# Selective scan: the inputs of two states in one product of 256 columns, over three PSUM banks

**Profile.** One profiled execution on the slowest core, in us unless ns is written; L12 is line 12 of the kernel. 1 busy time (PEld: TensorE's weight loads), 2 busy tenths in 40 slices (PEclk: granted clock), 3 DMA queues, 4 the chain that ended last, 5 costly groups with the idle time before them and its releaser, 6 DMA issues.

```text
span 2361.9 us, 38397 instructions
## 1 busy us (share of the span) xinstructions
PE 2001.9 (85%) x13457; PEld 1445.2 (61%) x13457; DVE 1547.3 (66%) x4059; ACT 1150.6 (49%) x2563; POOL 989.3 (42%) x1470
## 2 busy tenths in 40 slices
PE   5999957899994699965678899589999999997991
PEld 4888844566652456542256577368788787774670
DVE  4876657456668455656586779578888888765333
ACT  2357647334437434327475657155555655552330
POOL 3248751112113212210033446366766767764445
PEclk9999978999985799975689999899999999998996
DMA  7124430000000210010000000411111111135543
GB/s 263 45 70 140 152 120 1 1 2 2 2 30 0 103 53 2 2 38 1 0 1 1 1 1 1 158 41 41 49 51 45 41 41 46 46 98 168 122 135 105
DMA packets 57694, 130.97 MB, mean 55 GB/s; under 512 B 6656, under 2 KB 23552, under 8 KB 55520
## 3 DMA queue, kind: packets, MB, share of 16 engines
q1 hardware_dynamic: 52656, 115.80, 14.4%
q0 software_dynamic: 4560, 12.46, 2.5%
q10 hardware_dynamic: 288, 0.26, 0.0%
HBM read 100.31 MB, written 26.08 MB: 54 GB/s over the span
## 4 chain that ended last, share of the span: by engine, by line
PE 49%; DVE 9%; ACT 6%; issue 3%; POOL 2%; DMA 1%; SPq 0%; POOLq 0%; another core or an unknown queue 0%; DVEq 0%; ACTq 0%
PE ps L2716 4%; PE ps L2370 4%; PE ps L2738 3%; PE ps L2762 3%; PE ps L3170 3%; PE ps L2770 2%; PE ps L2707 2%; PE ps L2698 2%; PE ps L2699 2%; PE ps L2390 2%; PE ps L1112 2%; PE ps L2726 2%; PE ps L1072 2%; PE ps L2779 1%; PE ps L1139 1%
## 5 line engine op out<-in xcount | busy, mean ns | idle before, releaser
L3026 POOL TENSOR_TENSOR K<-K 128x512 f32<-128x512 f32 x128 | 145.1, 1134 | 146.4 <-DVE K L2823 146.3
L2422 DVE TENSOR_TENSOR_SCAN W<-W,ps 128x512 f32<-128x512 f32 x128 | 153.9, 1214 | 57.8 <-PE ps L2370 27.9
L1305 ACT ACTIVATE K<-ps 128x768 f32<-128x768 f32 (+1 forms) x128 | 110.5, 864 | 152.8 <-PE ps L1112 151.3
L2370 PEld LDWEIGHTS ps<-K 128*128 128x128 f32 x1024 | 135.3, 198 | 78.9 <-issue 44.4
L2287 POOL TENSOR_TENSOR W<-W,K 128x512 f32<-128x512 f32 x64 | 95.4, 1491 | 208.2 <-PE ps L2393 95.4
L2966 ACT ACTIVATE K<-ps,K 128x256 f32<-128x256 f32 x128 | 60.6, 474 | 213.3 <-DVE K L2807 213.3
L2370 PE MATMUL ps<-K 128*128 128x128 f32 x1024 | 142.1, 284 | 23.2 <-DVE W L2422 22.9
L237 POOL TENSOR_SCALAR Z<-Z 128x1 f32<-128x1 f32 x80 | 19.0, 237 | 326.9 <-DVE Z L232 326.9
L2818 DVE TENSOR_SCALAR K<-ps,K 128x128 f32<-128x128 f32 x384 | 130.9, 404 | 27.5 <-POOL K L3043 27.1
L1350 POOL CAST K<-K 128x8 bf16<-128x8 f32 x64 | 15.0, 234 | 290.5 <-issue 156.5
L2716 PE MATMUL ps<-K 128*128 128x256 f32 x512 | 131.8, 380 | 0.7 <-ACT K L2985 0.7
(11 more groups left out here) (527 smaller groups left out, 5802.5 us busy)
## 6 DMA issues: line engine op xcount, KB each, us to landing
W<-split_weights SPq DMA_DIRECT2D x32, 768.0 KB, 4.4
split_weights<-W SPq DMA_DIRECT2D x40, 384.0 KB, 2.6
W<-in_m SPq DMA_DIRECT2D x32, 256.0 KB, 4.3
results<-K SPq DMA_DIRECT2D x63, 128.0 KB
W<-split_weights SPq DMA_DIRECT2D x1, 5376.0 KB, 16.8
W<-in_wproj SPq DMA_DIRECT2D x16, 256.0 KB, 3.0
W<-in_m SPq DMA_DIRECT2D x32, 128.0 KB, 5.0
W<-split_weights SPq DMA_DIRECT2D x1, 3072.0 KB, 20.9
```

The lines of the kernel that those rows point to most:

```text
L1305: e.activation(to, made, ACT.Exp, scale=self.SCALE).then_inc(*self.up("exp"))
L2370: m = e.matmul(ps[1 + 2 * (n % 2)][:, b * 128:(b + 1) * 128], self.dtuT[h][:, i, b * 128:(b + 1) * 128], self.diag[s % 4][:, b * 128:(b + ...
L2422: e.tensor_tensor_scan(self.st[i % 3], self.a[i % 3], ps[1 + 2 * (i % 2)][:, :], 0.0, ALU.mult, ALU.add).then_inc(*sig.up("m scan"))
L3026: e.tensor_tensor(Pv, Pv, st[:, 4:6].unsqueeze(2).to_broadcast([128, 2, 256]), ALU.mult).then_inc(*sig.up("x scaled"))
```

**Timings so far.**

- time, median of 3 (lowest to highest): 2360.46 us (2355.11 to 2363.13)
- span of the profiled execution: 2361.9 us
- first and last scan input (line 2370): 1188.5 and 1485.2 us
- PE busy over the span: 2001.9 us (85%)
- DVE busy: 1547.3 us (66%)
- ACT busy: 1150.6 us (49%)
- POOL busy: 989.3 us (42%)

**Task.**

```python
def _L3_attn_ref(x, W_in, conv_w, conv_b, W_x, W_dt, b_dt, A_log, D, W_out):
    d, S, R = conv_b.shape[0], A_log.shape[1], W_dt.shape[0]
    xp, z = jnp.split(x @ W_in, 2, axis=-1)
    ...                                   # depthwise convolution of three taps
    xc = jax.nn.silu(xc)
    x_dbl = xc @ W_x
    dt_in, Bm, Cm = x_dbl[..., :R], x_dbl[..., R:R + S], x_dbl[..., R + S:]
    dt = jax.nn.softplus(dt_in @ W_dt + b_dt)
    A = -jnp.exp(A_log)

    def step(h, ins):
        u_t, dt_t, B_t, C_t = ins
        dA = jnp.exp(dt_t[:, :, None] * A)
        h = dA * h + dt_t[:, :, None] * B_t[:, None, :] * u_t[:, :, None]
        y_t = jnp.einsum('bds,bs->bd', h, C_t)
        return (h, y_t)
    ...
    y = jnp.swapaxes(yT, 0, 1) + xc * D
    return (y * jax.nn.silu(z)) @ W_out
```

**Change tried.** The inputs of a pair of items (states `s` and `s+1` of one block) come from one set of four products with 256 columns. Their right side is a diagonal in which the columns of the two states alternate, so that the results of the two states alternate along the row as well, and each scan reads every second element of 1,024 in two neighbouring banks. The first half of a pair's result goes to bank 1 or 3 by turns, the second always to bank 2. The rows of C move from bank 2 to bank 0, into one order of use with the projections. The columns of B, which were 16 products of 16 columns, are turned from the rows of B by four transposes; ScalarE copies those rows out of PSUM first. ScalarE does several evictions one step earlier, and the diagonals and rows of C at the beginning of a step.

```diff
-        self.xp, self.Crow, self.diag, self.diagD = a.ring(2, 2, 258), a.ring(4, 512), a.ring(4, 512), a.new(4, 128)
+        self.xp, self.Crow, self.diag, self.diagD = a.ring(2, 2, 258), a.ring(4, 512), a.ring(2, 4, 256), a.new(4, 128)
...
-        order = front[0] + front[1] + [(kind, h, j) for h in range(2) for kind in ("z", "out") for j in range(4)]
...
+        at = {0: 0, 1: 1, 2: 2, 3: 3, 7: 4, 8: 5, 9: 6, 10: 7, 11: 8, 12: 9, 13: 10, 15: 11, 16: 12, 17: 13, 18: 14}
+        order = list(front[0])
+        for n in range(self.FIRST, self.LAST):
+            if n > self.FRONT[0][1][-1]:
+                order += [front[1][at[ph]] for h, ph in self.during(self.FRONT, n) if h and ph in at]
+                order += [("z", h, ph) for h, ph in self.during(self.GATES, n) if ph < 4]
+                order += [("out", h, ph // 2) for h, ph in self.during(self.BACK, n) if ph % 2 == 0]
+            if n in self.spread_at:
+                if n > 0:
+                    order.append(("spread", *self.spread_at[n]))
+        self.number = {use: n for n, use in enumerate(order)}
...
+    def made(self, n):
+        m, j = divmod(n, 2)
+        first = 512 + 512 * (m % 2)
+        return self.g.PS[:, first:first + 1024].rearrange("p (t j) -> p j t", j=2)[:, j, :]
...
+    def pe_inputs(self, t, m, part):
+        sig, (h, s, i) = self.sig, self.items[2 * m]
+        t.wait_ge(sig["m kept"], self.number["turn", h, i] + 1)
+        t.wait_ge(sig["m diagonal"], 16 * h + s + 2)
+        t.wait_ge(sig["m scan"], 2 * m if part else 2 * m - 2)
+        if part:
+            t.wait_ge(sig["m spread"], 2)
+        bank = self.ps[2 if part else 1 + 2 * (m % 2)]
+        for c in range(2):
+            b = 2 * (part ^ (m % 2)) + c
+            o = t.e.matmul(bank[:, c * 256:(c + 1) * 256], self.dtuT[h][:, i, b * 128:(b + 1) * 128],
+                           self.diag[s // 2 % 2][:, b, :], start=True, stop=True)
+        if part:
+            o.then_inc(*sig.up("m bu", 2))
...
# TensorE
                 elif ph == 9:
                     u = self.number["columns", h, 0]
                     self.free(t, u)
+                    t.wait_ge(sig["m kept"], self.number["rows", h, 1] + 1)
                     for b in range(4):
-                        for i in range(4):
-                            m = e.matmul(self.bank(u)[:, b * 16:(b + 1) * 16], self.xc[h][:, i, b * 128:(b + 1) * 128],
-                                         Wx[:, i, 128:144], start=i == 0, stop=i == 3)
+                        m = e.transpose(self.bank(u)[:, b * 16:(b + 1) * 16], self.tmp[4][0:16, b * 128:(b + 1) * 128],
+                                        g.C[0:16, 0:16])
...
-            if 0 <= n < self.N:
-                h, s, i = self.items[n]
-                t.wait_ge(sig["m kept"], self.number["turn", h, i] + 1)
-                t.wait_ge(sig["m diagonal"], 16 * h + s + 1)
-                t.wait_ge(sig["m scan"], n - 1)
-                for b in range(4):
-                    m = e.matmul(ps[1 + 2 * (n % 2)][:, b * 128:(b + 1) * 128],
-                                 self.dtuT[h][:, i, b * 128:(b + 1) * 128], self.diag[s % 4][:, b * 128:(b + 1) * 128],
-                                 start=True, stop=True)
-                m.then_inc(*sig.up("m bu"))
+            if 0 <= n < self.N and n % 2 == 0:
+                self.pe_inputs(t, n // 2, 0)
             if n in self.spread_at:
                 h, s = self.spread_at[n]
                 t.wait_ge(sig["m rows split"], h + 1)
                 t.wait_ge(sig["m selector"], 1)
-                t.wait_ge(sig["m spread"], 16 * h + s)
-                e.matmul(ps[2][:, :], self.sel[0:96, 16 + s:17 + s].to_broadcast([96, 128]), self.bc[h][0:96, :], start=True,
-                         stop=True).then_inc(*sig.up("m rows"))
+                if n > 0:
+                    self.free(t, self.number["spread", h, s])
+                else:
+                    t.wait_ge(sig["m spread"], s)
+                e.matmul(ps[0 if n > 0 else 2][:, :], self.sel[0:96, 16 + s:17 + s].to_broadcast([96, 128]), self.bc[h][0:96, :],
+                         start=True, stop=True).then_inc(*sig.up("m made" if n > 0 else "m rows"))
+            if 0 <= n < self.N and n % 2:
+                self.pe_inputs(t, n // 2, 1)
...
# VectorE
-                e.tensor_tensor_scan(self.st[i % 3], self.a[i % 3], ps[1 + 2 * (i % 2)][:, :], 0.0, ALU.mult,
+                e.tensor_tensor_scan(self.st[i % 3], self.a[i % 3], self.made(i), 0.0, ALU.mult,
                                      ALU.add).then_inc(*sig.up("m scan"))
...
# ScalarE; the x, rows, columns, dt and z evictions move to the step of their products
         for n in range(self.FIRST, self.LAST):
+            if n - 1 in self.spread_at:
+                self.spread(a, n - 1, *self.spread_at[n - 1])
...
-                if 1 <= ph < 5:
-                    i = ph - 1
+                if ph < 4:
+                    i = ph
...
+                elif ph == 8:
+                    u = self.number["rows", h, 1]
+                    a.wait_ge(sig["m made"], u + 1)
+                    a.wait_ge(sig["m kept"], u)
+                    a.wait_ge(sig["m rows split"], h)
+                    e.activation(self.tmp[4][0:96, :], self.bank(u)[0:96, :], ACT.Copy).then_inc(*sig.up("m kept"))
...
+    def spread(self, a, n, h, s):
+        g, sig, ps, e = self.g, self.sig, self.ps, a.e
+        r, end = 16 * h + s, 16 * h + s - 4
+        a.wait_ge(sig["m kept"], self.number["columns", h, 0] + 1)
+        if r >= 4:
+            a.wait_ge(sig["m bu"], self.last(*divmod(end // 2 * 2 + 1, 16)) + 1)
+        for b in range(4):
+            m = e.activation(self.diag[s // 2 % 2][:, b, :].rearrange("p (n j) -> p j n", j=2)[:, s % 2, :], g.ident, ACT.Copy, scale=self.BT[h][:, b, s:s + 1])
+        m.then_inc(*sig.up("m diagonal"))
+        if r >= 4:
+            self.read(a, self.last(*divmod(end, 16)) + 1)
+        if n > 0:
+            u = self.number["spread", h, s]
+            a.wait_ge(sig["m made"], u + 1)
+            a.wait_ge(sig["m kept"], u)
+            e.activation(self.Crow[s % 4], ps[0][:, :], ACT.Copy).then_inc(*sig.up("m kept"))
+        else:
+            a.wait_ge(sig["m rows"], r + 1)
+            e.activation(self.Crow[s % 4], ps[2][:, :], ACT.Copy).then_inc(*sig.up("m spread"))
```

More of the change, by code:

```diff
@@ L2259, in __init__ @@
                  + [("dt", h, j) for j in range(4)] + [("turn", h, j) for j in range(4)] for h in range(2)]
-        order = front[0] + front[1] + [(kind, h, j) for h in range(2) for kind in ("z", "out") for j in range(4)]
-        self.number, self.alone = {use: n for n, use in enumerate(order)}, len(front[0])
         self.spread_at = {-4: (0, 0), -2: (0, 1), 61: (1, 0), 63: (1, 1)}
@@ L2266, in __init__ @@
                 self.spread_at[n + 1] = (h, m // 8 * 2 + 2 + m % 8 // 3)
+        self.alone = len(front[0])
+        at = {0: 0, 1: 1, 2: 2, 3: 3, 7: 4, 8: 5, 9: 6, 10: 7, 11: 8, 12: 9, 13: 10, 15: 11, 16: 12, 17: 13, 18: 14}
[9 more added lines that the diff above has]
+        self.number = {use: n for n, use in enumerate(order)}
     def during(self, pieces, n):
@@ L2284, in read_item @@
         eng.wait_ge(sig["m scan"], i + 1)
-        eng.wait_ge(sig["m spread"], 16 * h + s + 1)
+        self.crow_made(eng, h, s)
         eng.wait_ge(sig["m total"], i - 4)
@@ L2291, in free, with crow_made @@
         t.wait_ge(self.sig["m kept"], u - 1 if u < self.alone else u)
+    def made(self, n):
+        m, j = divmod(n, 2)
+        first = 512 + 512 * (m % 2)
+        return self.g.PS[:, first:first + 1024].rearrange("p (t j) -> p j t", j=2)[:, j, :]
+    def crow_made(self, eng, h, s):
+        if ("spread", h, s) in self.number:
+            eng.wait_ge(self.sig["m kept"], self.number["spread", h, s] + 1)
+        else:
+            eng.wait_ge(self.sig["m spread"], 2 if h == 0 else 0)
+    def pe_inputs(self, t, m, part):
[12 more added lines that the diff above has]
+            o.then_inc(*sig.up("m bu", 2))
     def last(self, h, s, i=3):
@@ L2445, in split_rows @@
         sig, e, bc, r = self.sig, v.e, self.bc[h], self.tmp[4]
[L2446 to L2450, removed]
+        v.wait_ge(sig["m kept"], self.number["rows", h, 1] + 1)
+        v.step(e.tensor_copy(bc[0:96, :], r[0:96, :]).then_inc(v.own, 1))
         for p0 in (32, 64):
             v.wait_ge(v.own, v.n)
-            v.step(e.tensor_tensor(r[p0:p0 + 32, :], b[p0:p0 + 32, :], bc[p0:p0 + 32, :], ALU.subtract).then_inc(v.own, 1))
+            v.step(e.tensor_tensor(r[p0:p0 + 32, :], r[p0:p0 + 32, :], bc[p0:p0 + 32, :], ALU.subtract).then_inc(v.own, 1))
             v.wait_ge(v.own, v.n)
[L2455 to L2460, removed]
+            v.step(e.tensor_copy(bc[p0:p0 + 32, :], r[p0:p0 + 32, :]).then_inc(v.own, 1))
+        v.wait_ge(v.own, v.n)
         v.step(e.tensor_tensor(r[64:96, :], r[64:96, :], bc[64:96, :], ALU.subtract).then_inc(v.own, 1))
@@ L2511, in act @@
```

(16 more changed lines are left out.)

**Outcome.** Run time went up by 0.67%.

The changed kernel takes 2374.79 us (2366.44 to 2381.98, 9 runs) against 2360.46 us: a ratio of 1.0067, 95% interval 1.0051 to 1.0084, so 12 to 20 us slower. Its profiled execution spans 2380.2 us, 18.3 more than that of before.

A forecast was written before the change was run, and what follows sets the result against it. The prediction took both TensorE and VectorE to bound the scan's end. Its terms, 7 + 9 - 4 - 5 = 7 us faster than 2360.46, gave 2353 us, range 2333 to 2374.

The forecast's parts named there:

- the middle bank: Second half of each pair's input waits for both scans before: about 3.5 us against 3.36, some 4 us lost over 30 pairs.
- the wide product over three banks: Input products of the scan: 9 us of gain in loaded stretches, less some 4 us lost at the one middle bank.
- The saving on TensorE: Input products of the scan: about 0.5 us saved on 64 pairs, 31 us in all, returned only where TensorE alone bounds.
- C's rows in bank 0: Bank shared with the projections, TensorE waiting in order for ScalarE's eviction: about 5 us lost.
- The 9 us in the loaded stretches: Where projections and gates load TensorE, 1330 to 1430 us, and beside the first projections: 9 us of gain.
- The handover: Between two pairs' scans: a gap of 0.86 us plus some 0.2 of handover, partly filled by VectorE's read.
- B's columns: In the chain they cost 4.27 and 5.91 us; four turns and one more eviction should leave about 7 us of gain.
- The rival that the prediction named: Bank 0 stalls the middle bank's product 1 us at some 28 spreads, gap 0.3 us more a pair: near 2380; slower, 0.27.

**Why the prediction was wrong.**

**The main cause.** The change lost its time to the one PSUM bank that every pair of items shares. Each pair's second half goes to the same bank 2 (the middle bank), and its products start only when both scans of the pair before have ended; so scan, product and scan follow one another, and VectorE stands idle meanwhile. With one more bank for the inputs, so that no product waits for the pair just before, the kernel took 2356.94 us (ratio to the kernel before 0.9992, 0.9972 to 1.0013) instead of 2374.79 (1.0067); in the traces the stage, from its first projection to its last output product, fell from 377.2 to 356.1 us, by 21 us. From item 60 to 124, where TensorE's granted clock was 1.00 in all three traces, the kernel before took 125.9 us, the changed one 135.8 and the one with the fourth bank 123.1. That run frees the bank by adding two channel blocks' sums into one, so it leaves out their separate outputs; the same joining with the middle bank kept left the last items where they were (57.9 us). The other suspect, bank 0, which C's rows now share with the projections, is worth less: with a bank of their own for C's rows in the changed kernel it took 2372.57 us (1.0053, 1.0029 to 1.0077).

In terms of the prediction's sum, the step that failed is the wide product over three banks: 9 us of gain less 4 for the middle bank, so 5 us gained. With all the rest as in the changed kernel, the old products (four of 128 columns for each item) gave a stage of 362.5 us and the wide ones 377.2: 14.7 us lost in the traces, about 10 by the ratios of whole executions (1.0024 and 1.0067).

The Trainium skill ("PSUM — Partial Sum Buffer", section "PSUM bank collisions raise a hardware error") says that PSUM is to be guarded by bank and group of partitions, not by address. By that rule the second half could not start early in columns of bank 2 that a scan still in this bank had left behind. After every other pair it would not have to wait for the scan's end: the scans of those pairs read bank 2 first and end in bank 3, but the kernel waits for whole scans. No run here shows what an earlier start would give.

**The saving on TensorE was priced too high.** The prediction took four products of 256 columns for 0.5 us a pair cheaper than eight of 128, 31 us in all, by setting the busy time of the old products (2.22 us a pair) against 1.73 us for eight records of the new shape. Both stream 1,024 columns a pair; only weight loads and instructions are halved. The two are not one measure. The busy time counts each record to its modelled end and so takes in the overlap with the products behind it; the chain counts from end to end. In busy time the new products took 2.18 us a pair (139.6 us over 64), hardly less than 2.22. In one measure, the chain of waits of the kernel before, where TensorE ran on without a gap, has one item at 0.89 us:

```profile
1451.32 0.89 PE ps L2370 x8
1452.21 0.86 PE ps L2390 x2
1453.07 0.89 PE ps L2370 x8
```

With the fourth bank, in a stretch of the same kind, half a pair takes:

```profile
1449.46 0.86 PE ps L2327 x4
1450.32 0.86 PE ps L2426 x2
1451.18 0.86 PE ps L2327 x4
```

Streaming, that is 0.03 us an item, or 4 us over 128. The busy time of all input products fell from 142.1 to 139.6 us. The most that the wide products showed, with the fourth bank, was 6.4 us of the stage (362.5 to 356.1 us, against the old products with C's rows in bank 0 as well). That is not the wide product's alone: the old products had two input banks and waited for a scan once in each 13.42 us of the chain, whereas with four banks the chain from 1428 to 1456 us holds TensorE's products only. No run gives the old products four banks, so the two effects are not separated.

**The 9 us in the loaded stretches did not come.** The prediction expected the wide products to gain where projections and gates load TensorE, and the middle bank to cost only in about 30 undisturbed pairs, beside which nothing else runs. The wait is on every pair. Items 60 to 92, with the gates and the output product, went from 72.5 to 77.9 us at the full clock; with the fourth bank they took 73.8, so the middle bank is 4.1 of that. Items 24 to 60 went from 88.5 to 99.8 us, but there the granted clock fell as well, from 0.98 to 0.89 on average; TensorE had stood idle there for up to 6.25 us at a time.

**The handover was priced too low.** The prediction put the gap between two pairs' scans at 1.06 us and a pair at about 3.5 us. The gap is 1.28 us. The 0.86 us that it took for the product is the spacing in a stream, from end to end; what VectorE waits for is the time from the first record's start to the last one's end. That is 1.03 us in a stream of the changed kernel and 1.13 us behind the wait:

```profile
1458.47 1.13 PE L2327 MATMUL ps<-K 128*128 128x256 f32 x4 [0.76 <-DVE W L2458]
1460.29 1.03 PE L2327 MATMUL ps<-K 128*128 128x256 f32 x4
```

The other 0.15 us is the signal there and back, for which 0.2 had been allowed. A pair takes 3.61 us against 3.34 in the kernel before (53.5 us over 16 pairs). That makes 4.4 us in the 16 undisturbed pairs alone, where the prediction gave 4 us to 30.

**Two terms came out near their forecast, in one trace each.** B's columns from transposes, with ScalarE's new order, shortened the stage by 6.3 us where 7 was forecast for B's columns; timed alone the two were not told from no change (0.9984, 0.9959 to 1.0009). C's rows in bank 0 were to cost 5 us: they cost 7.9 in the trace with the old products and 3.7 with the wide ones, where the next product waits 3.82 us for a scan in place of the wait at bank 0. The clock clouds both: over the stage it was 0.93 before, 0.94 with the first of these changes alone and 0.92 with both, which may be worth some 4 and 7 us of the two differences (an estimate: 0.01 and 0.02 of a stage of about 360 us).

Taken one after the other, the steps of the stage are -6.3 us for columns and order, +7.9 for bank 0 and +14.7 for the wide products in three banks, +16.3 in all (360.9 to 377.2). By the ratios of whole executions they are about -4, +9 and +10 us, each uncertain by 6 to 8. The rival that the prediction named, stalls at bank 0 with a longer gap, had both causes right, but not their sizes: it gave bank 0 28 us (28 stalls of 1 us) and the gap 0.3 us a pair more than forecast, and the gap was 0.22 longer. Its terms, added to the forecast, also make 2390 us or more (28 and 9 on 2353, for 30 pairs), not the 2380 named.

**What to carry to other kernels.**

Before widening a product, count its columns: if they stay the same, only weight loads and instructions fall, and in a stream that hides them this is a few hundredths of a microsecond. A wider output takes more PSUM; where that turns two alternating buffers into one and a half, price the chain consumer, signal, weight load, product, signal, consumer over every round, against what its engines overlapped before. When the profile lays a wait to an engine that had ended well before, look for the other semaphore, and give the suspected buffer one more bank to see the wait go.

**What the runs showed of the hardware that was not expected.**

Fp32 products of 128 columns streamed nearly as fast as those of 256 (0.89 and 0.86 us for the same 512 columns at the full clock), although the weight loads' records are longer than the spacing of the products (about 190 ns each, while eight records of products follow one another in 0.89 us). From the first record's start to the last one's end, two products of 256 columns took 1.13 us after a wait and 1.03 us in a stream. VectorE's scan read every second element over two banks at the pace of a contiguous one (1210 against 1214 ns).
